# Reordering steps 0 and 1 of a fused recurrent and mixture-of-experts layer on one core

## Chip, cores and metric

The kernel runs on one core of one Trainium2 chip. The metric is the device time of one execution in microseconds (us): 181.39 us before the change, the median of three runs (181.14 to 181.59). The profiled execution is another one, of 181.99 us, and its span, which the times in the trace count from, is 180.2 us.

## What is computed

The reference is one layer on 4 sequences of 256 tokens with 256 channels, 1024 tokens in all:

```python
xn = _layernorm(x, axis=-1)
s = _L0_attn_ref(xn, ...)             # the recurrent branch
g = _silu(_L0_ffn_ref(xn, ...))       # the experts
x = x + s * g

# recurrent branch
zxbcdt = u @ W_in.T                   # z (512), x (512) with B and C (64 each), dt (4)
dt = softplus(dt + dt_bias)
xBC = silu(conv over 4 tokens of xBC + b_conv)
Y = scan over time with decay exp(-exp(A_log) * dt), plus x * D
y = rmsnorm(Y * silu(z)) * norm_w
s = y @ W_out.T

# experts: 8, each with 256 slots; every token goes to its best two
h = gelu(disp @ fc1_w + fc1_b)        # per expert 256 x 256 by 256 x 1024
eo = h @ fc2_w + fc2_b                # per expert 256 x 1024 by 1024 x 256
y[token] += gate * eo[slot]
```

## The kernel before

Each engine has a program of its own, written out by hand, and waits for the others through counting semaphores. What an engine does next is thus fixed by the order of its program: an instruction whose input is late also holds back all that stands behind it on that engine. The same holds for SP, which issues most of the DMAs: a wait there holds back every later transfer.

After the layer norm, the router and the projection of z, the program runs in eight steps, one for each expert `e`. The parts that this case is about:

- **Inputs of an expert.** POOL gathers the rows of the expert's tokens from DRAM into `slots` (`gather`, L487). SP turns them by DMA into `slots_t` (`turn_slots`, L358); for expert 0 PE turns them. SP loads the weights `w1` into one of two buffers (`load_w1`, L345) and `w2` into one of three.
- **Split weights.** The first matrix of an expert is multiplied in three half-precision products. For that ACT squares and sums the weights (`square_w1`, L551), PE adds the sums over the partitions by a product with ones into bank 0 (`weight_squares`, L1278), DVE makes a scale from that in four tiny instructions (`scales`, L929 to L908), ACT writes the high half (`high_w1`, L570) and DVE the low half (`low_w1`, L979). The high half overwrites the place where the squares went, and the load of `w1` for expert e+2 waits until `low_w1(e)` has read the buffer.
- **Expert.** `fc1` (L1313, 48 products of 128x256 in half precision, eight tiles in four banks), `gelus` (ACT, L635, eight tiles), `fc2` in two halves (L1338, eight full-precision products each), `expert_rows` (DVE, L1075, two instructions), a scatter by POOL (L508). In PE's program `fc1(e + 1)` stands ahead of `fc2(e)`. A tile of `fc1` from the fifth on waits for the gelu four tiles back; the first two tiles of `fc1(e)` wait for `expert_rows(e - 2)`, since they share its banks.
- **Projection and convolution.** The projection of x, B and C has ten pieces `project_x(j)` (L1217, six half-precision products of 128x512 each) in three banks. ACT multiplies a piece with the last tap (`first_tap`, L597), DVE adds the other three taps from the same bank (`convolve`, L994, three instructions), and ACT takes the silu (`conv_silu`, L604). `project_x(j)` waits for the convolution of piece j-3, which frees its bank. Pieces 5 to 9 need the turned rows of the second half of the tokens, four DMA transposes (`turn_xn(1)`, L382).
- **Function tables.** Gelu and silu need different tables on ACT. The tiny activation on `nothing` only draws the load of the gelu table ahead.
- **Scan.** DVE builds decay products in `mix` (`scan_mix(0)`, L1030 and L1032, eight instructions) from `decays`, which comes through DRAM: `decay_t` is stored (L396), then loaded back on all partitions (L362).

The names that follow are of step 0 (`e == 0` in each loop) and step 1. In step 0 PE runs `fc1(1)`, `project_x(5)` and `(6)`, half of `fc2(0)`, `project_x(7)`, the other half, `project_x(8)` and `(9)`; in step 1 `fc1(2)`, the two halves of `fc2(1)` and `channels(0)` (L1351 to L1359), and then comes `fc1(3)`.

Of the kernel before, what the change touches and what calls it, by code (L numbers as in the profile page):

```python
# [11 lines left out]
ACT = mybir.ActivationFunctionType  # L12
# [12 lines left out]
def layer(nc, x, w_in_t, w_small, head_params, channel_params, w_out_t,  # L25
# [9 lines left out]
    FT = HIDDEN // P  # L35
# [22 lines left out]
    with ExitStack() as ctx:  # L58
# [192 lines left out]
        w1_split = sem("w1_split")  # L251
# [91 lines left out]
        def _(sp):  # L343
# [46 lines left out]
                             ).then_inc(xn_stored, 16)  # L390
            turn_xn(0)
            sp.dma_start(wout[:, :, :], w_out_t.rearrange("(h p) d -> p h d", p=P)).then_inc(wout_loaded, 16)
            sp.wait_ge(w1_split, 1)
            load_w1(2)
            sp.wait_ge(decay_t_ready, 1)
            sp.dma_start(decay_dram, decay_t[:, :]).then_inc(decay_stored, 16)  # L396
            turn_slots(1)
            turn_xn(1)
            sp.wait_ge(w1_split, 2)
            load_w1(3)  # L400
# [124 lines left out]
        def _(act):  # L525
# [147 lines left out]
                A.activation(moe_s[:, t, :], moe[:, t, :], ACT.Silu).then_inc(moe_silu, 1)  # L673

            gelus(0)
            square_w1(2)
            first_tap(3)
            first_tap(4)
            for e in range(E):
                if e in (2, 3, 5):  # L680
                    copy_x((e - 1) // 2)
                if e == 3:
                    copy_s(0)
                if e + 1 < E:
                    gelus(e + 1)
                if e == 2:
                    bias_rows(2)
                if e == 0:
                    act.wait_ge(moe_cleared, 16 * TOKENS // (4 * P))
                    act.wait_ge(gates_known, 1)  # L690
                    bias_rows(0)
                if e == 1:
                    square_w1(3)
                    scale_wout()
                if e + 2 < E:
                    high_w1(e + 2)
                if e + 1 in SPLIT:
                    high_w2(e + 1)
                if e == 0:
                    first_tap(5)  # L700
                    first_tap(6)
                    conv_silu(0)
                    conv_silu(1)
                    first_tap(7)
                    for j in range(2, 5):
                        conv_silu(j)
                    first_tap(8)
                    first_tap(9)
                    A.activation(nothing[:, 1:2], nothing[:, 0:1], ACT.Gelu)
                if e == 1:  # L710
                    bias_rows(1)
                if 1 <= e and e + 3 < E:
                    square_w1(e + 3)
                if e + 2 in SPLIT:
                    square_w2(e + 2)
                if e == 3:
                    bias_rows(3)
                if 3 <= e and e + 1 < E:
                    bias_rows(e + 1)
                if e == 2:  # L720
                    for j in range(5, NX):
                        conv_silu(j)
                    A.activation(nothing[:, 1:2], nothing[:, 0:1], ACT.Gelu)
                    square_g(0)
                if e in (3, 5):
                    square_g(e // 2)
# [7 lines left out]
        def _(dve):  # L734
# [387 lines left out]
            for e in range(E):  # L1122
# [4 lines left out]
                    finish_mix(b)  # L1127
                if e == 3:
                    sum_heads(0)
                if e + 2 < E:  # L1130
                    scales(e + 2)
                elif e == E - 2:
                    last_scales()
# [6 lines left out]
                if e + 2 < E:  # L1140
                    low_w1(e + 2)
                if e == 0:
                    convolve([5])
                    convolve([6])
                if e == 2:
                    scan_mix(1)
# [29 lines left out]
        def _(pe):  # L1176
# [141 lines left out]
            def fc2(e, h):  # L1318
# [8 lines left out]
                    pe.wait_ge(eo_ready, (e - 1) * CH + h + 1)  # L1327
                dst, rows = bank[FC1_BANKS[h]][:, 0:DM], slice(h * P, (h + 1) * P)
                for f in range(FT):
                    if e in SPLIT:  # L1330
                        if f % 2 == 0:
                            pe.wait_ge(hid_split, (splits_to(e) - 1) * FT // 2 + f // 2 + 1)
                        for a, b in PRODUCTS:
                            last = T.matmul(dst, hids[:, a, f, rows], w2s[:, b, f, :],  # L1334
                                            start=(f == 0 and (a, b) == PRODUCTS[0]),
                                            stop=(f == FT - 1 and (a, b) == PRODUCTS[-1]))
                    else:
                        last = T.matmul(dst, hid[:, e % 2, f, rows], w2[:, e % 3, f, :],  # L1338
                                        start=(f == 0), stop=(f == FT - 1))
# [77 lines left out]
            for e in range(E):  # L1417
                if e + 1 < E:
                    fc1(e + 1, range(CH))
                    if e not in (1, 3):  # L1420
                        weight_squares(e + 2)
                    if e in (4, 6):
                        row_sums(e // 2 - 1)
                    fc1(e + 1, range(CH, FT))
                    if e == 3:
                        weight_squares(5)
                if e == 0:
                    project_x(5)
                    project_x(6)
                if e in (2, 3, 5):  # L1430
                    mixed((e - 1) // 2)
                fc2(e, 0)
                if e == 0:
                    project_x(7)
                if e == 1:
                    weight_squares(3)
                if e == 3:
                    row_sums(0)
                fc2(e, 1)
# [47 lines left out]
```

## Time and profile before

| | |
|---|---|
| median of three runs | 181.39 us |
| profiled execution, its time | 181.99 us |
| its span | 180.2 us |
| PE busy with products | 171.2 us (95%) |
| DVE busy | 134.8 us (75%) |
| ACT busy | 132.8 us (74%) |
| POOL busy | 59.9 us (33%) |
| granted clock of PE | full in all 40 slices |

PE is busy nearly all the time, and the idle rest is made of short gaps, of which several lie between 40 and 80 us, in steps 0 and 1. Busy time of PE is modelled: two groups that follow each other without a gap overlap in it by some 0.16 us. A gap in the list below stands in brackets, with what ended it.

### The profile page before, as it was taken

How to read it: one execution, taken by the hardware profiler on the slowest of the kernel's cores; microseconds unless marked ns; L12 is line 12 of the kernel's file. 1: busy time of each engine (PE TensorE's matmuls, PEld its weight loads, DVE VectorE, ACT ScalarE, POOL GpSimd, SP SyncE). 2: the span in 40 equal slices, each digit the busy share in tenths (PEclk: the TensorE clock that was granted, in tenths of full speed). 3: DMA queues.
4: the chain of work that ended last, by engine and by line, in shares of the span. 5: the costliest groups of instructions: out<-in, count | busy, mean ns of one | idle time of the engine just before them, and what ended most of it. 6: DMA issues, size and time to landing. Idle time of an engine off the chain costs nothing.

```text
span 180.2 us, 3180 instructions
## 1 busy us (share of the span) xinstructions
PE 171.2 (95%) x1113; PEld 138.4 (77%) x1113; DVE 134.8 (75%) x324; ACT 132.8 (74%) x221; POOL 59.9 (33%) x70
## 2 busy tenths in 40 slices
PE   5899989998999999999999999999999999999992
PEld 6767445584857678889888898888899888889781
DVE  0783999899929799390997067699967889896685
ACT  2257799989898589999989899489799467071150
POOL 7198004730300077133038012600280330336050
PEclk9999999999999999999999999999999999999999
DMA  4899996464899999899979943995392280052546
GB/s 142 283 419 408 374 159 179 139 254 87 155 314 302 163 376 210 233 314 307 162 216 286 289 60 68 283 274 165 105 246 29 68 223 0 2 57 33 120 158 218
DMA packets 34896, 35.50 MB, mean 197 GB/s; under 512 B 14040, under 2 KB 30912, under 8 KB 34880
## 3 DMA queue, kind: packets, MB, share of 16 engines
q1 hardware_dynamic: 30944, 30.83, 61.5%
q0 software_dynamic: 3072, 4.14, 15.2%
q10 hardware_dynamic: 864, 0.33, 0.9%
q8 instruction: 9, 0.15, 0.4%
q14 instruction: 7, 0.06, 0.1%
HBM read 26.94 MB, written 5.26 MB: 179 GB/s over the span
## 4 chain that ended last, share of the span: by engine, by line
PE 60%; DVE 12%; DMA 11%; issue 7%; ACT 4%; POOL 2%; SPq 1%; POOLq 0%; DVEq 0%; ACTq 0%
PE bank L1338 21%; PE bank L1313 19%; PE bank L1217 4%; DMA slots<-xn_rows,gather_i 3%; PE bank L1368 3%; PE bank L1334 3%; DMA x_sb<-x 2%; DMA moe_rows<-eo,row_i 2%; DMA w<-moe_rows 2%; PE bank L1381 2%; POOL slots L487 2%; PE bank L1188 2%; DVE hid L888 2%; PE bank L1369 1%; DMA slots_t<-slots 1%
## 5 line engine op out<-in xcount | busy, mean ns | idle before, releaser
L1313 PE MATMUL bank<-slots_t,w1s 128*128 128x256 f16 x384 | 44.3, 273 | 1.0 <-DMA slots_t<-slots 0.5
L508 POOL DMA_INDIRECT moe_rows<-eo,row_i x16 | 27.5, 1721 | 47.1 <-DVE eo L1075 44.3
L1338 PE MATMUL bank<-w,hid 128*128 128x256 f32 x192 | 43.1, 380 | 0.0
L1313 PEld LDWEIGHTS bank<-slots_t,w1s 128*128 128x128 f16 x384 | 37.2, 99 | 7.2 <-DMA slots_t<-slots 1.0
L635 ACT ACTIVATE hid<-bank,b,fc_back 128x256 f32<-128x256 f32 x64 | 34.8, 572 | 10.0 <-PE bank L1313 6.7
L1338 PEld LDWEIGHTS bank<-w,hid 128*128 128x128 f32 x192 | 35.9, 190 | 4.8
L487 POOL DMA_INDIRECT slots<-xn_rows,gather_i x16 | 17.9, 1118 | 51.6 <-DMA slots_t<-slots 41.5
L979 DVE SCALAR_TENSOR_TENSOR w1s<-w,to_half,w1s 128x2048 f16<-128x2048 f32 x8 | 18.7, 2344 | 5.7 <-ACT w1s L570 5.7
L994 DVE SCALAR_TENSOR_TENSOR conv<-bank,taps,conv 128x510 f32<-128x510 f32 (+2 forms) x30 | 21.8, 744 | 0.9
L570 ACT ACTIVATE w1s<-w,to_half 128x2048 f16<-128x2048 f32 x8 | 16.1, 2008 | 0.6 <-DVEq L939 0.6
L551 ACT ACTIVATE w1s<-w 128x2048 f16<-128x2048 f32 x8 | 15.2, 1895 | 0.0
L1234 PE MATMUL bank<-xn_t,win 128*128 128x512 f32 x32 | 14.8, 602 | 0.0
L1217 PE MATMUL bank<-x_sb,w 128*128 128x512 f16 x60 | 13.9, 379 | 0.4 <-issue 0.4
L646 ACT ACTIVATE xn_t<-bank,dt_sb 128x128 f32<-128x128 f32 x32 | 8.6, 377 | 6.4 <-PE bank L1359 6.4
L1217 PEld LDWEIGHTS bank<-x_sb,w 128*128 128x128 f16 x60 | 5.7, 98 | 7.2 <-issue 1.0
L1334 PE MATMUL bank<-win,x_sb 128*128 128x256 f16 x96 | 10.8, 273 | 0.0
L1030 DVE TENSOR_TENSOR_SCAN mix<-decays,ident_row 128x256 f32<-128x256 f32 x16 | 10.7, 668 | 0.0
L1334 PEld LDWEIGHTS bank<-win,x_sb 128*128 128x128 f16 x96 | 9.4, 98 | 1.1
L1234 PEld LDWEIGHTS bank<-xn_t,win 128*128 128x128 f32 x32 | 5.7, 190 | 5.6 <-issue 5.6
L1368 PE MATMUL bank<-mix,xn_t 128*128 128x256 f32 x32 | 9.6, 383 | 0.0
L597 ACT ACTIVATE conv<-bank,taps 128x512 f32<-128x512 f32 x10 | 6.5, 680 | 3.1 <-PE bank L1217 3.1
L1075 DVE SCALAR_TENSOR_TENSOR eo<-bank,slot_gate,eo 128x256 f32<-128x256 f32 x12 | 5.5, 476 | 4.4 <-PE bank L1338 3.8
(203 smaller groups left out, 260.4 us busy)
## 6 DMA issues: line engine op xcount, KB each, us to landing
w<-fc_w SPq DMA_DIRECT2D x16, 1024.0 KB, 7.1
decays<-decay_rows SPq DMA_DIRECT2D x4, 512.0 KB, 5.7
x_sb<-x SPq DMA_DIRECT2D x2, 512.0 KB, 5.8
moe_rows<-eo SPq DMA_DIRECT2D x2, 512.0 KB, 12.4
b<-fc_b SPq DMA_DIRECT2D x8, 128.0 KB, 8.1
xn_rows<-xh SPq DMA_DIRECT2D x2, 512.0 KB, 8.2
w<-x SPq DMA_DIRECT2D x1, 1024.0 KB, 5.6
w<-moe_rows SPq DMA_DIRECT2D x4, 256.0 KB, 3.3
```

The source lines that it names most:

```text
L487: G.indirect_dma_start(out=slots[:, e % 2, h, :], out_offset=None, in_=xn_dram, in_offset=bass.IndirectOffsetOnAxis(ap=gather_i[:, h, e:e ...
L508: G.indirect_dma_start(out=moe_dram, out_offset=bass.IndirectOffsetOnAxis(ap=row_i[:, h, e:e + 1].bitcast(U32), axis=0), in_=eo[:, u, h, : ...
L551: A.activation(junk, w1[:, e % 2, :, :].rearrange("p k f -> p (k f)"), ACT.Square, accum_out=squares[:, e + 1:e + 2]).then_inc(w1_squared, 1)
L570: A.activation(w1s[:, e % 2, 0, :, :].rearrange("p k f -> p (k f)"), w1[:, e % 2, :, :].rearrange("p k f -> p (k f)"), ACT.Copy, scale=to_ ...
L635: A.activation(hid[:, e % 2, f, :], bank[FC1_BANKS[f % NB1]][:, 0:CAP], ACT.Gelu, bias=b1[:, e, f:f + 1], scale=fc1_back[:, e + 1:e + 2]). ...
L979: V.scalar_tensor_tensor(w1s[:, e % 2, 1, :, :].rearrange("p k f -> p (k f)"), w1[:, e % 2, :, :].rearrange("p k f -> p (k f)"), to_half[: ...
L994: V.scalar_tensor_tensor(acc[:, :, d:], src[:, :, 0:SEQ - d], tap(m, TAPS - 1 - d), acc[:, :, d:], ALU.mult, ALU.add).then_inc(conv_steps ...
L1217: last = T.matmul(bank[X_BANK[j % 3]][:, :], win16[:, a, k, m * P:(m + 1) * P], xn16_t[:, b, k, n * SPAN:(n + 1) * SPAN], start=(k == 0 an ...
L1234: last = T.matmul(bank[Z_BANK[j]][:, :], win[:, k, c:c + P], xn_t[:, k, n * SPAN:(n + 1) * SPAN], start=(k == 0), stop=(k == KD - 1))
L1313: last = T.matmul(dst, w1s[:, e % 2, a, k, f * P:(f + 1) * P], slots_t[:, e % 2, b, k, :], start=(k == 0 and (a, b) == PRODUCTS[0]), stop= ...
L1334: last = T.matmul(dst, hids[:, a, f, rows], w2s[:, b, f, :], start=(f == 0 and (a, b) == PRODUCTS[0]), stop=(f == FT - 1 and (a, b) == PRO ...
L1338: last = T.matmul(dst, hid[:, e % 2, f, rows], w2[:, e % 3, f, :], start=(f == 0), stop=(f == FT - 1))
```

## The change

Within the programs of the engines for steps 0 and 1, these things change place. No instruction is added or left out.

- **SP:** the store of `decay_t` and `turn_slots(1)` now stand ahead of `load_w1(2)`.
- **ACT:** `square_w1(2)` goes from ahead of `gelus(1)` to behind it; `first_tap(5)` and `first_tap(6)` go ahead of `high_w1(2)`; the load of the gelu table goes ahead of `first_tap(8)` and `first_tap(9)`.
- **DVE:** `convolve([5])` goes ahead of `scales(2)`.
- **PE:** the small product `weight_squares(2)` goes from inside `fc1(1)` to behind `project_x(6)`; `weight_squares(3)` goes from between the halves of `fc2(1)` to ahead of the last two products of the first half.

```diff
@@ sync @@
             turn_xn(0)
             sp.dma_start(wout[:, :, :], w_out_t.rearrange("(h p) d -> p h d", p=P)).then_inc(wout_loaded, 16)
-            sp.wait_ge(w1_split, 1)
-            load_w1(2)
             sp.wait_ge(decay_t_ready, 1)
             sp.dma_start(decay_dram, decay_t[:, :]).then_inc(decay_stored, 16)
             turn_slots(1)
+            sp.wait_ge(w1_split, 1)
+            load_w1(2)
             turn_xn(1)
@@ scalar @@
             gelus(0)
-            square_w1(2)
             first_tap(3)
             first_tap(4)
             for e in range(E):
@@
                 if e == 0:
+                    square_w1(2)
+                    first_tap(5)
                     act.wait_ge(moe_cleared, 16 * TOKENS // (4 * P))
                     act.wait_ge(gates_known, 1)
                     bias_rows(0)
+                    first_tap(6)
@@
                 if e == 0:
-                    first_tap(5)
-                    first_tap(6)
                     conv_silu(0)
                     conv_silu(1)
                     first_tap(7)
                     for j in range(2, 5):
                         conv_silu(j)
+                    A.activation(nothing[:, 1:2], nothing[:, 0:1], ACT.Gelu)
                     first_tap(8)
                     first_tap(9)
-                    A.activation(nothing[:, 1:2], nothing[:, 0:1], ACT.Gelu)
@@ vector @@
+                if e == 0:
+                    convolve([5])
                 if e + 2 < E:
                     scales(e + 2)
@@
                 if e == 0:
-                    convolve([5])
                     convolve([6])
@@ tensor, fc2 @@
                 for f in range(FT):
+                    if (e, h, f) == (1, 0, FT - 2):
+                        weight_squares(3)
@@ tensor, steps @@
-                    if e not in (1, 3):
+                    if e not in (0, 1, 3):
                         weight_squares(e + 2)
@@
                 if e == 0:
                     project_x(5)
                     project_x(6)
+                    weight_squares(2)
@@
                 fc2(e, 0)
                 if e == 0:
                     project_x(7)
-                if e == 1:
-                    weight_squares(3)
```

ACT's program around `gelus(1)`, as the difference of the two orders (`L635` is a gelu, `L551` the squares, `L597` a first tap, `L655` the bias rows, `L570` the high half, `L604` a silu):

```order
 L635 ACTIVATE hid<-bank,b,fc_back 128x256 [waits fc1_psum] x7
-L551 ACTIVATE w1s,squares<-w 128x2048 [waits w1_loaded0]
 L597 ACTIVATE conv<-bank,taps 128x512 [waits proj_psum,taps_ready] x2
 L635 ACTIVATE hid<-bank,b,fc_back 128x256 [waits fc1_psum,scales_ready]
 L635 ACTIVATE hid<-bank,b,fc_back 128x256 [waits fc1_psum] x7
+L551 ACTIVATE w1s,squares<-w 128x2048 [waits w1_loaded0]
+L597 ACTIVATE conv<-bank,taps 128x512 [waits proj_psum,taps_ready]
 L655 ACTIVATE eo<-b,slot_gate 128x256 [waits b2_loaded0,gates_known,moe_cleared]
 L655 ACTIVATE eo<-b,slot_gate 128x256
+L597 ACTIVATE conv<-bank,taps 128x512 [waits proj_psum,taps_ready]
 L570 ACTIVATE w1s<-w,to_half 128x2048 [waits w1_squared,scales_ready]
-L597 ACTIVATE conv<-bank,taps 128x512 [waits proj_psum,taps_ready] x2
```

The squares of expert 2 and both first taps now stand between the last gelu of expert 1 and the high half of expert 2.

DVE's program behind `convolve([4])` (`L994` is a convolution instruction, `L929` to `L908` are the scales, `L979` is the low half):

```order
-L929 TENSOR_SCALAR sums<-bank,b_total 128x1 [waits sums_psum,gates_known]
+L994 SCALAR_TENSOR_TENSOR conv<-bank,taps,conv 128x2x255 [waits tap_ready,gates_known]
+L994 SCALAR_TENSOR_TENSOR conv<-bank,taps,conv 128x2x254 [waits conv_steps]
+L994 SCALAR_TENSOR_TENSOR conv<-bank,taps,conv 128x2x253 [waits conv_steps]
+L929 TENSOR_SCALAR sums<-bank,b_total 128x1 [waits sums_psum]
 L933 TENSOR_SCALAR exps<-sums 128x1 [waits dve_steps,sums_read]
 L908 TENSOR_SCALAR to_half<-exps 128x1 [waits dve_steps]
 L908 TENSOR_SCALAR fc_back<-exps 128x1
 L979 SCALAR_TENSOR_TENSOR w1s<-w,to_half,w1s 128x2048 [waits dve_steps,w1_high]
```

The convolution of piece 5 now precedes the scales that ACT's high half waits for.

SP's program behind the load of `wout` (`L345` is a load of `w1`, `L358` and `L382` are DMA transposes):

```order
 L392 DMA wout<-w_out_t 128x4x256
-L345 DMA w<-fc_w 128x2x1024 [waits w1_split]
-L396 DMA decay_rows<-decay_t 32x128 [waits decay_t_ready]
+L394 DMA decay_rows<-decay_t 32x128 [waits decay_t_ready]
 L358 DMA_TRANSPOSE slots_t<-slots 128x4x128 [waits slots_loaded1]
 L358 DMA_TRANSPOSE slots_t<-slots 128x4x128
+L345 DMA w<-fc_w 128x2x1024 [waits w1_split]
 L382 DMA_TRANSPOSE x_sb<-xh 128x4x128 x4
 L345 DMA w<-fc_w 128x2x1024 [waits w1_split]
```

The load of expert 2's weights now stands behind the wait for the gathered rows of expert 1, and directly ahead of the four transposes of the second token half.

## Rows read from the trace of the kernel before

**Rows 1.** The chain that ended last, 34 to 76 us: start, length, what.

```profile
34.27 5.91 DMA slots<-xn_rows,gather_i
...
41.44 2.56 DMA slots_t<-slots
...
73.55 2.01 ACT w1s L570
```

**Rows 2.** PE's timeline, 44 to 80 us: start, length, instructions [idle before, releaser].

```profile
44.04 1.48 PE L1313 MATMUL bank<-slots_t,w1s 128*128 128x256 f16 x12 [0.48 <-DMA slots_t<-slots]
...
45.50 4.09 PE L1313 MATMUL bank<-slots_t,w1s 128*128 128x256 f16 x36
50.03 2.75 PE L1217 MATMUL bank<-x_sb,w 128*128 128x512 f16 x12 [0.44 <-issue]
...
60.82 2.75 PE L1217 MATMUL bank<-x_sb,w 128*128 128x512 f16 x12
63.41 2.78 PE L1313 MATMUL bank<-slots_t,w1s 128*128 128x256 f16 x24
66.40 2.79 PE L1313 MATMUL bank<-slots_t,w1s 128*128 128x256 f16 x24 [0.21 <-ACT hid L635]
...
78.48 1.47 PE L1313 MATMUL bank<-slots_t,w1s 128*128 128x256 f16 x12 [0.28 <-DVE eo L1075]
```

**Rows 3.** SP's timeline, 33 to 49 us: DMA issues.

```profile
33.11 0.37 SPq L345 DMA_DIRECT2D w<-fc_w  x1
...
42.75 5.21 SPq L382 DMA_TRANSPOSE x_sb<-xh  x4
48.00 0.58 SPq L345 DMA_DIRECT2D w<-fc_w  x1
```

**Rows 4.** DMA issues of 28:31, 33:34, 45:46 and 50:51 us: last number us to landing.

```profile
slots<-xn_rows,gather_i POOLq DMA_INDIRECT x2, 2.9
...
w<-fc_w SPq DMA_DIRECT2D x1, 1024.0 KB, 4.9
...
x_sb<-xh SPq DMA_TRANSPOSE x2, 2.7
...
slots_t<-slots SPq DMA_TRANSPOSE x1, 10.6
```

**Rows 5.** ACT's timeline, 41 to 70 us.

```profile
41.47 1.90 ACT L551 ACTIVATE w1s<-w 128x2048 f16<-128x2048 f32 x1
...
50.10 0.89 ACT L655 ACTIVATE eo<-b,slot_gate 128x256 f32<-128x256 f32 x2
...
54.05 1.28 ACT L604 ACT_TABLE_LOAD   x1
...
56.65 0.72 ACT L604 ACTIVATE xc<-conv,chan 128x512 f32<-128x512 f32 x1 [0.58 <-ACT bc L604]
...
58.24 1.93 ACT L604 ACTIVATE xc<-conv,chan 128x512 f32<-128x512 f32 x3
...
64.40 1.28 ACT L709 ACT_TABLE_LOAD   x1
...
65.80 4.00 ACT L635 ACTIVATE hid<-bank,b,fc_back 128x256 f32<-128x256 f32 x8
```

**Rows 6.** DVE's timeline, 52 to 79 us.

```profile
52.91 2.35 DVE L979 SCALAR_TENSOR_TENSOR w1s<-w,to_half,w1s 128x2048 f16<-128x2048 f32 x1 [3.60 <-ACT w1s L570]
55.18 4.52 DVE L994 SCALAR_TENSOR_TENSOR conv<-bank,taps,conv 128x510 f32<-128x510 f32 x6
...
68.07 0.68 DVE L1030 TENSOR_TENSOR_SCAN mix<-decays,ident_row 128x256 f32<-128x256 f32 x1
...
72.81 0.22 DVE L929 TENSOR_SCALAR sums<-bank,b_total 128x1 f32<-128x1 f32 x1 [1.01 <-PE bank L1278]
...
77.86 0.87 DVE L1075 SCALAR_TENSOR_TENSOR eo<-bank,slot_gate,eo 128x256 f32<-128x256 f32 x2
```

**Rows 7.** The page's costliest groups: first taps, count | busy us, mean ns | idle before.

```profile
L597 ACT ACTIVATE conv<-bank,taps 128x512 f32<-128x512 f32 x10 | 6.5, 680 | 3.1 <-PE bank L1217 3.1
```

## The prediction

> **What bounds the kernel now.** I read the chain of waits first. From the moment expert 1's gathered rows land to step 3 it is almost all PE; where it leaves PE, it names who is late: the gather and the turning of expert 1's slots [rows 1], and in step 1 the scales of expert 3, the high half on ACT and the low half on DVE. PE's timeline says what these cost: idle gaps of 0.48 us at 44.04 (slots not turned), 0.44 us at 50.03, 0.21 us at 66.40 (first gelu of expert 2 late, behind a table load) and 0.28 us at 78.48, where `fc1(3)` waits for `expert_rows(1)` [rows 2]. The gap at 50.03 is put down to issue; the wait of that instruction which can have been last is for the second half's turned rows, issued from 42.75 to 47.96 [rows 3] with 2.7 us to landing [rows 4]. Then the programs of ACT and DVE in order of time, because the change moves work there: what stands on DVE between `convolve([4])` and the scales of expert 3? It waits 3.60 us for the high half at 52.91 and 1.01 us for PE's squares at 72.81 [rows 6]. All that is moved lies ahead of 78.48. Behind it the programs are as before, so the question is one: when does `fc1(3)` start?
>
> **SP and the DMAs.** Expert 1's last gather lands 5.91 us after 34.27 [rows 1], beside the load of `w1(2)`, issued at 33.11 [rows 3] and landed 4.9 us later [rows 4], at 38.0. With the load out of the way I give that gather the 2.9 us that two earlier ones took [rows 4]: landed at about 37.2. Two transposes follow, 1.26 us to the second issue (40.18 to 41.44) and 2.56 us from there to landing [rows 1]: turned at some 41.0 instead of 44.0. PE is ready 0.48 us before 44.04, at 43.56, so this gap goes for any landing of the gather from 2.9 to 5.3 us. Back to back a group starts some 0.16 us before the modelled end of the last one (60.82 + 2.75 = 63.57 against 63.41 [rows 2]), so `fc1(1)` starts at 43.40.
>
> The load of `w1(2)` goes out at about 39.8 and, at 4.9 us, lands at 44.7. Its reader on ACT comes at 49.3, so that costs nothing. The turned rows of the second half are queued behind it. Their four issues take 5.21 us [rows 3], from about 40.2 to 45.4. In quiet the last would land 2.7 us after its own start at 44.1, at 46.8. If none moves before the load is through, and each then takes as long as its issue, 1.3 us, it is 44.7 + 5.2 = 49.9. I take the middle, 48.4; PE wants them at 48.64, and waits of up to half a microsecond here end in a wait that comes later anyway (at `project_x(9)`, below). The next load, 48.00 before [rows 3], and all behind it go out some 2.5 us earlier. The decay store goes earlier too; its reader `scan_mix(0)` comes at 68. These two cost and give nothing.
>
> **PE to 61 us.** `fc1(1)` took 44.04 to 49.59 with 0.14 us of squares inside. From 43.40, without them, it ends at 48.80. `project_x(5)` starts at 48.64 instead of 50.03. Two pieces take 2.59 us (60.82 to 63.41 [rows 2]): 51.23. Here `weight_squares(2)` now waits for ACT's squares.
>
> **ACT and DVE, the long way.** The first instruction behind `gelus(1)` started at 50.10 [rows 5]; with `fc1(1)` ending 0.79 us earlier it starts at 49.31. It is now `square_w1(2)`: 1.89 us to the next instruction, 1.99 us with the read of its sum [rows 5]. So the sum is there at 51.30, PE's small product passes at about 51.36, and `fc2(0)` starts at 51.50. PE's lead is then 1.12 us. Onward on the path that I hold to be the slowest:
>
> - `first_tap(5)`: 51.20 + 0.68 [rows 7] = 51.88. Piece 5 itself is done at 48.64 + 1.46 = 50.1.
> - `convolve([5])`: 51.93 + 2.22 = 54.15 (six instructions take 4.52 us, less 0.08 of overlap with the next, so 0.74 each [rows 6]).
> - `scales(2)`: 0.74 us, from 72.81 to the high half at 73.55 [rows 6, 1]: 54.89. Before, it had ended ahead of 52.91, 4 us sooner.
> - `high_w1(2)`: 2.01 us [rows 1], 56.90. `low_w1(2)`: 2.27 us to the next instruction (52.91 to 55.18 [rows 6]), 59.18.
> - `convolve([6])`: 61.40. `expert_rows(0)`: 0.87 us less the overlap, 0.79 [rows 6]: 62.19. `convolve([7])`: 64.41.
> - `convolve([8])` needs `first_tap(8)`. ACT: the silu table from 56.90; 2.60 us to the second silu (54.05 to 56.65 [rows 5]), 59.50; that silu and `first_tap(7)`, 0.6 us each (three silus take 1.93 us, of which the last has 0.72 [rows 5]), 60.70; three silus, 62.63; gelu table and `nothing`, 1.40 us (64.40 to 65.80 [rows 5]), 64.03; the tap, 64.71. DVE waits 0.3 us.
> - `convolve([8])` and `([9])`: 4.43 us, 69.18. `scan_mix(0)`: 68.07 to 71.80 before (72.81 less 1.01 of idle [rows 6]), 3.7 us: 72.9.
>
> `scales(3)` can thus start at **72.9**, against 72.81 before. The reorder removes 3.60 us of waiting at 52.91, but puts in 3.2 us ahead of `convolve([5])` (DVE's wait before began at 52.91 − 3.60 = 49.31 and the scales took 0.7 us, so piece 4 is through at 48.65; from there to 51.93) and 2.0 us ahead of `low_w1(2)`: DVE ends step 0 some 1.1 us later, and it had 1.01 us to spare.
>
> **Back to PE.** With a lead of 1.12 us `project_x(9)` would start at 60.82 + 1.29 − 1.12 = 60.99. It needs the bank that `convolve([6])` frees at 61.45. The lead shrinks to 0.66 us. `fc1(2)`: 62.75 instead of 63.41. `gelus(2)` waits for `first_tap(9)` on ACT: 64.03 + 0.57 + 0.57 (a tap of 0.68 less the overlap), so 65.17 instead of 65.80 [rows 5]; PE's fifth tile goes 0.60 us after that, 65.77, instead of 66.40 [rows 2]. The table load no longer stands between the last tap and the gelus, but ACT comes to it later. `square_w1(3)` is through 1.99 us after the gelus, at 65.17 + 3.90 + 1.99 = 71.06, and the moved `weight_squares(3)` is done by 71.3, ahead of DVE at 72.9: its move gives nothing. PE then reaches `fc1(3)` at 78.20 − 0.64 + 0.1 = 77.65. But scales, high half, low half and `expert_rows(1)` follow `scales(3)` as before, 5.67 us to PE's restart: 72.9 + 5.67 = 78.5. The 0.28 us gap [rows 2] grows to 0.9 us.
>
> **Sum.** −0.48 and −0.44, with 0.16 us of overlap regained at each, and −0.14 for the squares moved out: −1.39 at `project_x(5)`. +0.14 for the squares and +0.13 for the wait for their sum: −1.12 at `fc2(0)`; +0.46 for `project_x(9)` (−0.66); +0.02 at the gelu (−0.64); +0.1 at the squares; +0.6 at `fc1(3)`. Rounded, 0 to +0.1 us. The profiled execution would read 182.05 of 181.99; against the median, which is 0.6 us lower, **181.4 us**.
>
> **A page against the rows.** Rows first: a transpose issued at 50.72, behind 2.6 MB of loads from SP (two of 1024 KB, one of 512, one of 128), took 10.6 us to land; one in quiet took 2.7 [rows 4]. The Trainium skill, "DMA: Bandwidth & Descriptors", on HWDGE ordering, "Queues, rings and completion order", says that SP owns one queue row and that on each DMA engine the descriptors of it are consumed in ring order. By that the turned rows move only after `w1(2)`, which gives the late end of my bounds, 49.9 at most; if they could pass the load, it is 46.8. The sum would be 0.2 us more by the rule's worst and nothing less without it. That it speaks against putting the load directly ahead of the transposes is the slower rival below.
>
> **Rivals.**
> - *PE's lead survives (faster).* If DVE's path is shorter than summed (`gelus(1)` done sooner, no wait at `convolve([8])`), each 0.1 us comes through, until PE itself is last: 78.48 − 77.65 = 0.83 us, 180.6 us. For it: every gap on PE's timeline that the change aims at does close. Against it: the pieces of the path are rows that hardly vary, and DVE had only 1.01 us to spare. It counts as over 0.3% only if the path is 0.55 us shorter than I sum. Chance 0.26.
> - *Turned rows late (slower).* One mechanism: the four transposes behind 1 MB. It decides from 49.7 on, for then piece 5 (1.46 us) is done after 51.20 and `first_tap(5)` moves, and with it the whole path one for one. The bounds per transpose are 2.7 and 10.6 us from issue [rows 4]; the slow one had 2.6 MB ahead of it, here 1 MB is. At 49.9, above, it would cost 0.2 us; at 50.8, which is 40.2 + 10.6, 1.1 us or 182.5. Were that the first transpose alone, with three more at 1.3 us, it would be 54.7 and 5 us more, 186.4; a queue 2.6 times as long isn't this one, so I leave that end out. Chance 0.24, with any other lengthening of the path beyond 0.55 us in it.
> - *Nothing of it is late.* DVE is off by under 0.5 us: 180.9 to 181.9, my forecast. Chance 0.50.
>
> **Numbers.** 0.3%, 0.54 us, is about what a measurement of this kernel tells from no change. The forecast's own range is 180.9 to 181.9. Taking in the faster end at 180.6 less the spread of runs (0.25 us) gives 180.4; on the slower side 182.5 takes in turned rows at 50.8.
>
> **What would show it.** In the profile after: no gap at 44; `project_x(5)` by 48.9; DVE idle about 3 us ahead of `convolve([5])` and 2 us ahead of `low_w1(2)`; a short PE gap ahead of `project_x(9)`; `scales(3)` at 72.9 right behind the scan, with no idle time; a PE gap of 0.9 us ahead of `fc1(3)` at 78.5. I am wrong if `scales(3)` starts before 72.3 or after 73.4, or if anything behind 78.5 keeps a distance other than before.

## The result and the profile after

The changed kernel took **182.93 us** (median of 5 runs, 182.51 to 186.49) beside 181.59 us of the kernel before (5 runs, 181.14 to 181.86) on the same chip: a ratio of **1.0067, 95% interval 1.0036 to 1.0098**. It is slower, and outside the range that was forecast. A median here counts all executions of a kernel, while a ratio leaves out those more than 1.5% above the fastest: the 186.49, and five of the twelve of e12 below. The profiled execution took 183.27 us (span 181.5) against 181.99 (180.2) before, so 1.3 us are to be found in it.

PE's timeline of the changed kernel, columns as in [rows 2]:

```profile
35.36 5.40 PE L1314 MATMUL bank<-slots_t,w1s 128*128 128x256 f16 x48
40.60 2.75 PE L1218 MATMUL bank<-x_sb,w 128*128 128x512 f16 x12
43.19 5.40 PE L1314 MATMUL bank<-slots_t,w1s 128*128 128x256 f16 x48
50.90 2.75 PE L1218 MATMUL bank<-x_sb,w 128*128 128x512 f16 x12 [2.31 <-issue]
...
64.50 5.43 PE L1314 MATMUL bank<-slots_t,w1s 128*128 128x256 f16 x48
...
79.79 1.47 PE L1314 MATMUL bank<-slots_t,w1s 128*128 128x256 f16 x12 [0.57 <-DVE eo L1075]
```

Two of the four gaps of [rows 2] are closed: `fc1(1)` follows without one at 43.19, and so does the first gelu's reader in `fc1(2)`. The one ahead of `project_x(5)` has grown from 0.44 to 2.31 us, and it starts at 50.90 where the forecast had 48.64. This gap is put down to issue, as it was before. The one ahead of `fc1(3)` has grown from 0.28 to 0.57 us. `fc1(3)` starts at 79.79 instead of 78.48, 1.31 us later, and the last DVE instruction ends the two kernels 1.29 us apart (178.95 and 177.66): behind `fc1(3)` nothing changed, as forecast. `fc1(0)` starts 0.20 us earlier here (35.36 against 35.56), ahead of all that was moved. Counted from it, `fc1(3)` comes after 44.43 us against 42.92, so steps 0 and 1 lost 1.5 us. This distance is used below to compare profiles whose starts differ.

What does the first instruction of `project_x(5)` wait for? SP's timeline of the changed kernel, and the DMA issue of 45:46 us (last number: us to landing, as in [rows 4]):

```profile
36.91 2.50 SPq L358 DMA_TRANSPOSE slots_t<-slots  x2
39.46 0.58 SPq L345 DMA_DIRECT2D w<-fc_w  x1
40.08 5.49 SPq L382 DMA_TRANSPOSE x_sb<-xh  x4
45.61 0.69 SPq L345 DMA_DIRECT2D w<-fc_w  x1
```

```profile
x_sb<-xh SPq DMA_TRANSPOSE x1, 6.6
```

The four issues stand where I put them (40.08 to 45.57, forecast 40.2 to 45.4), but the last transpose lands 6.6 us after its issue at about 44.2, at 50.8; `project_x(5)` starts 0.1 us later. POOL's timeline shows what else runs there:

```profile
41.58 1.20 POOL L487 DMA_INDIRECT slots<-xn_rows,gather_i  x1 [3.90 <-DMA slots_t<-slots]
43.08 1.00 POOL L487 DMA_INDIRECT slots<-xn_rows,gather_i  x1 [0.30 <-issue]
```

This is `gather(3)`, which waits for the slots of expert 1 to be turned. Before, it started 3.2 us later:

```profile
44.75 1.00 POOL L487 DMA_INDIRECT slots<-xn_rows,gather_i  x1 [6.88 <-DMA slots_t<-slots]
```

The windows of the changed kernel (length, busy time and instructions of PE, of its weight loads, of DVE, ACT and POOL, then granted clock, DMA share, GB/s) show the stretch between the load's landing and the rows':

```profile
45.00:46.00 1.00, 1.00 (x11) 0.90 (x10) 0.96 (x2) 0.83 (x2) 0.00 (x0) 1.00 1.47 194
46.00:47.00 1.00, 1.00 (x11) 0.90 (x10) 0.99 (x2) 0.90 (x2) 0.00 (x0) 1.00 0.83 57
47.00:48.00 1.00, 1.00 (x12) 0.89 (x10) 0.94 (x2) 0.82 (x3) 0.00 (x0) 1.00 0.84 76
```

`w1(2)` was through at 45.6 (39.5 + 6.1 us). The DMA engines then stay busy for 0.83 of their time and move only 57 and 76 GB/s. The profile splits this by queue; in 46:48 us (packets, MB, share of the 16 engines' time):

```profile
q0 software_dynamic: 26, 0.09, 62.4%
q1 hardware_dynamic: 205, 0.05, 21.1%
```

`q0` carries the gather here: with `gather(3)` held back (e4 below) it has no line in this stretch. `q1` carries what SP issues. So 26 packets of the gather take three times as much of the engines' time as 205 small packets of the transposes. By estimate from the row (0.624 of 2 us on 16 engines, over 26) a packet of the gather takes 0.8 us.

ACT and DVE show how the late rows run on:

```profile
52.46 0.69 ACT L597 ACTIVATE conv<-bank,taps 128x512 f32<-128x512 f32 x1 [1.37 <-PE bank L1218]
...
66.53 4.02 ACT L635 ACTIVATE hid<-bank,b,fc_back 128x256 f32<-128x256 f32 x8
```

```profile
53.25 2.31 DVE L994 SCALAR_TENSOR_TENSOR conv<-bank,taps,conv 128x510 f32<-128x510 f32 x3 [4.70 <-ACT conv L597]
...
58.25 2.35 DVE L979 SCALAR_TENSOR_TENSOR w1s<-w,to_half,w1s 128x2048 f16<-128x2048 f32 x1 [2.13 <-ACT w1s L570]
...
66.09 4.53 DVE L994 SCALAR_TENSOR_TENSOR conv<-bank,taps,conv 128x510 f32<-128x510 f32 x6 [0.27 <-ACT conv L597]
...
74.14 0.20 DVE L929 TENSOR_SCALAR sums<-bank,b_total 128x1 f32<-128x1 f32 x1
```

ACT is through with the squares at 51.08 and then waits 1.37 us for piece 5. `first_tap(5)` starts at 52.46 instead of 51.20, and everything behind it is late by the same 1.25 us: `scales(3)` at 74.14 instead of 72.9.

### The profile page after: what moved, and what is told of

It reads as the page before. It is cut to its first block, busy times and chain, and to the rows that moved or that the text cites. A ratio compares the mean times of both kernels' runs of the same rounds, so it can differ in the third digit from the quotient of the medians.

```text
span 181.5 us, 3180 instructions
## 1 busy us (share of the span) xinstructions
PE 171.8 (95%) x1113; PEld 139.4 (77%) x1113; DVE 134.5 (74%) x324; ACT 133.1 (73%) x221; POOL 61.4 (34%) x70
## 4 chain that ended last, share of the span: by engine, by line
PE 62%; DVE 16%; issue 8%; ACT 6%; DMA 4%; POOL 1%; SPq 0%; ACTq 0%; DVEq 0%; POOLq 0%
PE bank L1314 20%; PE bank L1341 15%; PE bank L1218 4%; PE bank L1182 4%; DVE conv L994 3%; PE bank L1235 3%; PE bank L1371 3%; PE bank L1337 3%; DVE mix L1030 3%; ACT w1s L570 2%; DMA w<-moe_rows 2%; DMA moe_rows<-eo,row_i 2%; PE bank L1384 2%; PE bank L1189 2%; DVE hid L888 2%
## 5 line engine op out<-in xcount | busy, mean ns | idle before, releaser
L635 ACT ACTIVATE hid<-bank,b,fc_back 128x256 f32<-128x256 f32 x64 | 34.9, 575 | 9.5 <-PE bank L1314 6.1
L487 POOL DMA_INDIRECT slots<-xn_rows,gather_i x16 | 19.8, 1237 | 49.4 <-DMA slots_t<-slots 39.3
L994 DVE SCALAR_TENSOR_TENSOR conv<-bank,taps,conv 128x510 f32<-128x510 f32 (+2 forms) x30 | 22.0, 744 | 5.8 <-ACT conv L597 5.1
L979 DVE SCALAR_TENSOR_TENSOR w1s<-w,to_half,w1s 128x2048 f16<-128x2048 f32 x8 | 18.8, 2344 | 4.3 <-ACT w1s L570 4.3
L570 ACT ACTIVATE w1s<-w,to_half 128x2048 f16<-128x2048 f32 x8 | 16.1, 2010 | 2.9 <-DVEq L939 2.8
L551 ACT ACTIVATE w1s<-w 128x2048 f16<-128x2048 f32 x8 | 15.2, 1895 | 0.0
L597 ACT ACTIVATE conv<-bank,taps 128x512 f32<-128x512 f32 x10 | 6.6, 679 | 2.8 <-PE bank L1218 2.8
L1053 DVE SCALAR_TENSOR_TENSOR xh<-xc,heads,bank 128x256 f32<-128x256 f32 x8 | 3.5, 475 | 6.8 <-PE bank L1372 6.8
```

The lines of the kernel that those rows point to most:

```text
L487: G.indirect_dma_start(out=slots[:, e % 2, h, :], out_offset=None, in_=xn_dram, in_offset=bass.IndirectOffsetOnAxis(ap=gather_i[:, h, e:e ...
L570: A.activation(w1s[:, e % 2, 0, :, :].rearrange("p k f -> p (k f)"), w1[:, e % 2, :, :].rearrange("p k f -> p (k f)"), ACT.Copy, scale=to_ ...
L635: A.activation(hid[:, e % 2, f, :], bank[FC1_BANKS[f % NB1]][:, 0:CAP], ACT.Gelu, bias=b1[:, e, f:f + 1], scale=fc1_back[:, e + 1:e + 2]). ...
L979: V.scalar_tensor_tensor(w1s[:, e % 2, 1, :, :].rearrange("p k f -> p (k f)"), w1[:, e % 2, :, :].rearrange("p k f -> p (k f)"), to_half[: ...
L994: V.scalar_tensor_tensor(acc[:, :, d:], src[:, :, 0:SEQ - d], tap(m, TAPS - 1 - d), acc[:, :, d:], ALU.mult, ALU.add).then_inc(conv_steps ...
```

## The experiments

Two theories, called **Q** and **P** where an expectation names them. Q: the turned rows land late, behind `w1(2)`, and the path through ACT and DVE is as I summed it. P: that path itself, the new order on ACT and DVE, costs more than summed. From e4 on there is a third, **G**: `gather(3)`, which now runs beside the load and the transposes, stretches them. "The change" below is the changed kernel. No kernel leaves out part of the computation.

**e1_sp_undone**: the change with SP's order of before.

```
+            sp.wait_ge(w1_split, 1)
+            load_w1(2)
             sp.wait_ge(decay_t_ready, 1)
             sp.dma_start(decay_dram, decay_t[:, :]).then_inc(decay_stored, 16)
             turn_slots(1)
-            sp.wait_ge(w1_split, 1)
-            load_w1(2)
             turn_xn(1)
```

> The change with SP's order as before: the load of w1(2) first, then the decay store, the turned slots, the turned rows. Theory Q (the rows of the second token half land late, because 1 MB is ahead of them in SP's queue): they land at about 49.8 us as before, project_x(5) starts near 49.9 instead of 50.9, but the slots' gap at 44 is back and with it gelus(1) and square_w1(2) end 0.65 us later than summed, at 51.85; first_tap(5) starts at 51.9 instead of 52.46, fc1(3) at 79.2. Time 0.4% over before, 182.3, some 0.5 us faster than the change. Theory P (the loss lies in the new order of ACT and DVE itself, the late rows don't matter): as the change, 182.9.

Measured: 182.59 us, ratio 1.0064 [1.0032, 1.0095]. The transposes land 2.5 to 3.5 us after their issue, but `fc1(1)` waits 0.99 us for its slots, `project_x(5)` starts at 49.88, `first_tap(5)` at 52.10, and DVE waits 4.39 us ahead of `convolve([5])`. The time lies between what Q and P said, 0.3 us from each, and decides nothing; the rows do. Rows from PE:

```profile
44.30 5.41 PE L1314 MATMUL bank<-slots_t,w1s 128*128 128x256 f16 x48 [0.99 <-DMA slots_t<-slots]
49.88 2.75 PE L1218 MATMUL bank<-x_sb,w 128*128 128x512 f16 x12 [0.17 <-issue]
...
79.44 1.47 PE L1314 MATMUL bank<-slots_t,w1s 128*128 128x256 f16 x12 [0.56 <-DVE eo L1075]
```

From `first_tap(5)` to `scales(3)` (73.79) are 21.69 us, the summed 21.7. Without PE's lead from SP's order the new order of ACT and DVE costs 1 us; the runs below show that with it the order only breaks even.

**e2_sp_alone**: the kernel before with SP's new order only (the SP part of the diff of the change).

> The kernel before with only SP's new order. square_w1(2) still stands ahead of gelus(1) and has to wait for w1(2), which lands at 45.6 instead of 38: gelus(1) starts near 48.7 instead of 45.0, fc1(1) stops for squares and gelus and ends at about 52, project_x(5) starts 1.9 us later than before. Time about 183.3, 0.9% over before, by both theories; if it were no slower than the change itself, moving square_w1(2) behind the gelus would not be needed for the SP order.

Measured: 185.63 us, 1.0252 [1.0193, 1.031]. The mechanism held: ACT, whose `square_w1(2)` still stands ahead of `first_tap(3)`, waits 4.09 us for the load, and PE 2.94 us for ACT. The size was off by 2.3 us. PE's row behind the wait, and the windows behind it:

```profile
47.57 0.35 PE L1278 MATMUL bank<-squares,ones 128*128 128x1 f32 x2 [2.94 <-ACT w1s L551]
```

```profile
48.00:49.00 1.00, 1.00 (x9) 0.77 (x7) 0.94 (x2) 1.00 (x3) 0.00 (x0) 0.67 0.97 389
49.00:50.00 1.00, 1.00 (x6) 0.68 (x5) 0.96 (x2) 0.94 (x3) 0.00 (x0) 0.50 1.01 397
50.00:51.00 1.00, 1.00 (x6) 0.73 (x5) 0.99 (x2) 0.56 (x1) 0.00 (x0) 0.50 1.06 377
51.00:52.00 1.00, 1.00 (x8) 0.71 (x7) 0.94 (x2) 0.56 (x1) 0.00 (x0) 0.62 1.03 254
```

The granted clock (the number ahead of the DMA share) is at 0.50, 1.2 GHz, from about 48.3 to 51.7. Over these four windows that is 4 − (0.67 + 0.50 + 0.50 + 0.62) = 1.71 us of lost clock. So this wait on PE cost more than its own length. Here the last row transpose took only 4.2 us, with the load ahead of it and `gather(3)` beside it at 41.97.

**e3_rows_first**: the change with the rows turned directly behind the decay store, in place of behind the load.

```
             sp.dma_start(decay_dram, decay_t[:, :]).then_inc(decay_stored, 16)
+            turn_xn(1)
             turn_slots(1)
             sp.wait_ge(w1_split, 1)
             load_w1(2)
-            turn_xn(1)
```

> The change with the four transposes of the second token half right behind the decay store, ahead of the slots of expert 1 and of w1(2). Theory Q: rows landed by 37, project_x(5) starts at 48.4 right behind fc1(1), first_tap(5) at 51.0 right behind square_w1(2), scales(3) at 72.7, fc1(3) at 78.4; the time falls to that of before within 0.2 us, 181.4. Theory P: stays at 182.9.

Measured: 181.84 us, 1.0026 [1.0003, 1.0049]: 0.4 us above what was expected, but of the loss of the change no more than the smaller part is left. `project_x(5)` follows `fc1(1)` with no gap (44.17 and 49.41), `fc1(3)` has a gap of 0.56 us and comes 42.95 us after `fc1(0)`.

**e4_gather_held**: the change, with POOL waiting for the turned rows ahead of `gather(3)`. SP's order, the load included, stays.

```
             gather(2)
+            pool.wait_ge(xn_turned[1], 16 * HALF)
             gather(3)
```

> The change with POOL's gather(3) held until the turned rows have landed. Theory G (gather(3), which now runs at 41.6 beside the load and the transposes, is what stretches them from my 48.4 to 50.8): rows land by 49.3, first_tap(5) at about 51.1, time near 181.6. Theory Q without G (only the 1 MB ahead and the pace of the transposes): rows land at 50 or later, time 182.3 to 182.9.

Measured: 181.86 us, 1.003 [0.9998, 1.0061]. Rows of PE, of DVE, and the DMA issue of 44:45 us with the queues of 46:48 us:

```profile
48.38 2.75 PE L1219 MATMUL bank<-x_sb,w 128*128 128x512 f16 x12
...
78.26 1.47 PE L1315 MATMUL bank<-slots_t,w1s 128*128 128x256 f16 x12 [0.56 <-DVE eo L1076]
```

```profile
51.72 2.31 DVE L995 SCALAR_TENSOR_TENSOR conv<-bank,taps,conv 128x510 f32<-128x510 f32 x3 [3.22 <-ACT conv L598]
56.72 2.35 DVE L980 SCALAR_TENSOR_TENSOR w1s<-w,to_half,w1s 128x2048 f16<-128x2048 f32 x1 [2.13 <-ACT w1s L571]
```

```profile
x_sb<-xh SPq DMA_TRANSPOSE x1, 4.0
```

```profile
q1 hardware_dynamic: 969, 0.47, 98.2%
```

With one gather held back the last transpose takes 4.0 us behind the same load and lands at about 47.9, inside my bounds and 0.5 us ahead of my middle, and SP's queue has the engines to itself. `project_x(5)` has no gap, and the path of the forecast stands: `convolve([5])` 51.72 (51.93), waits of 3.22 (3.2) and 2.13 (2.0) us, `scales(3)` 72.61 (72.9), PE's gap at `fc1(3)` 0.56 (0.9, so this one was 0.3 too long). P falls with e3 and e4.

**e11_held_again**: the same kernel once more, on another chip.

> The change with gather(3) held until the turned rows have landed, in more rounds beside the change. Theory G: no slower than before by more than 0.1%, and 0.5 us or more faster than the change in this job. Without G: equal to the change.

Measured: 181.83 us, 1.0016 [0.9994, 1.0037], and 10 of its 11 single times lie between 181.60 and 182.04. `fc1(3)` starts 42.96 us after `fc1(0)` (78.19 less 35.23), against 42.92 before: in the profile the change with its rows on time is worth the sum of the prediction, 0 to +0.1 us. The medians of e3, e4 and e11 lie 0.2 us above those of the kernel before, and e3's interval leaves out 1; where the rest of that lies was not traced.

**e5_change_again** and **e12_change_third**: the changed kernel itself, on the chips of the later runs.

> The change itself once more, for a second profile and beside the other kernels of this job. Theory G (gather(3) beside the transposes stretches them, each time): rows of the second half land at 50 to 51 again, project_x(5) at 50.9, 182.9. If the stretching is a matter of chance: rows land by 48.6 in this profile, as they did beside gather(3) where only SP's order was changed, and single times are spread between 181.8 and 183.3.

> The change a third time, 182.7 to 182.9, ratio about 1.005; the rows land 1.5 us or more later after their last issue than with gather(3) held (4.0 us there) by theory G.

Measured: 182.76 us, 1.0038 [1.0012, 1.0064], and 184.25 us, 1.0075 [1.0038, 1.0112]. Both are slower than the kernel before, as in the first measurement. The single times say more: e5 had three at 181.56 to 181.82, five at 182.55 to 183.26 and two above; e12 had three at 181.68 to 181.78, two at 182.7 and seven at 184.14 to 184.78, where e11 on the same chip hardly varied. The profiled execution of e12 is one of the 181.7: its row transposes took 6.6, 6.4, 6.1 and 4.9 us, less than the 5.5 that G expected for the last. PE waited only 0.44 us, and that cost nothing: `fc1(3)` starts 42.95 us after `fc1(0)`. Rows of PE in e12, and its queues in 46:48 us:

```profile
48.88 2.75 PE L1218 MATMUL bank<-x_sb,w 128*128 128x512 f16 x12 [0.44 <-issue]
...
78.16 1.47 PE L1314 MATMUL bank<-slots_t,w1s 128*128 128x256 f16 x12 [0.57 <-DVE eo L1075]
```

```profile
q1 hardware_dynamic: 1087, 0.26, 67.0%
q0 software_dynamic: 81, 0.20, 26.4%
```

The gather is there too, but its 81 packets take an estimated 0.1 us each. In the profile of e5, which starts `fc1(0)` 1.1 us later than the profile after (36.43), the last transpose took 5.7 us, PE waited 1.25 us, and `fc1(3)` came 43.37 us after `fc1(0)`; in its 46:48 us 48 packets of the gather take 56% of the engines' time. So the loss isn't a fixed one: the same program has its rows anywhere from 48.8 (e12) to 50.8 (the profile after), and they are the later, the longer the gather's packets take.

**e6_load_behind**: the change with the load behind the rows. Does the gather alone slow them?

```
             turn_slots(1)
+            turn_xn(1)
             sp.wait_ge(w1_split, 1)
             load_w1(2)
-            turn_xn(1)
```

> The change with the load of w1(2) behind the turned rows. Theory Q: with nothing ahead of them the four transposes land 2.7 to 3.5 us after their issue, by about 47, with gather(3) beside them; w1(2) then lands at about 50.5, square_w1(2) waits for it, first_tap(5) starts at about 52.5, and the time is that of the change, 182.9. Theory G alone: the transposes land 5 us or more after their issue though nothing is ahead of them.

Measured: 183.98 us (2 runs), 1.0128 [1.007, 1.0187]. The rows took 2.5 to 3.5 us to land, with `gather(3)` at 41.28 beside them, and `project_x(5)` starts at 48.28 with no gap. The gather without the load ahead doesn't make the rows late. The time is 1.1 us above what was expected. The load now is the late one: issued at 44.5, it takes 7.0 us, and ACT's squares and PE wait for it.

```profile
53.69 0.35 PE L1279 MATMUL bank<-squares,ones 128*128 128x1 f32 x2 [2.66 <-ACT w1s L551]
```

```profile
54.00:56.00 2.00, 2.00 (x9) 1.69 (x9) 1.70 (x3) 1.50 (x4) 0.00 (x0) 0.76 1.01 292
56.00:58.00 2.00, 2.00 (x6) 1.61 (x5) 1.03 (x5) 0.81 (x1) 0.00 (x0) 0.50 1.79 334
58.00:60.00 2.00, 2.00 (x10) 1.22 (x9) 0.77 (x1) 1.98 (x2) 0.00 (x0) 0.88 1.60 100
```

Again the clock falls after the wait, which had no place in what was expected.

**e7_table_and_sum**, run twice (again as **e10_table_and_sum_again**): the kernel before with the two small moves of the change alone, the gelu table ahead of the last two taps and `weight_squares(3)` two products earlier.

```
+                    A.activation(nothing[:, 1:2], nothing[:, 0:1], ACT.Gelu)
                     first_tap(8)
                     first_tap(9)
-                    A.activation(nothing[:, 1:2], nothing[:, 0:1], ACT.Gelu)
...
                 for f in range(FT):
+                    if (e, h, f) == (1, 0, FT - 2):
+                        weight_squares(3)
```

> The kernel before with two parts of the change alone: the gelu table loaded ahead of first_tap(8), and weight_squares(3) two products earlier. Theory Q (the path through ACT and DVE decides when fc1(3) starts, not the gaps of PE): gelus(2) starts at 64.4 instead of 65.8, scales(3) right behind the scan at 71.8 instead of 72.81, fc1(3) held by PE itself at about 77.7; 0.7 us faster than before, ratio 0.996. Theory P (these two give nothing either): as before, 1.000.

> The table and the small sum alone, in more rounds: 0.5 to 0.7 us faster than before, ratio 0.997, by theory Q; 1.000 by theory P.

Measured: 181.12 us, 0.9987 [0.9953, 1.0021], and 181.17 us, 0.9995 [0.9972, 1.0018]. The medians are 0.5 and 0.4 us below those of the kernel before (181.63 and 181.60), but neither interval leaves out 1: on the times this is inconclusive. In the profile of e7 the gaps at `gelus(2)` and at `fc1(3)` are gone and `fc1(3)` starts 42.18 us after `fc1(0)`, 0.74 us less than before. DVE goes from the scan to `scales(3)` (71.29) with no wait, where it waited 1.01 us before. Neither of the two moves was run alone, so which of them brings this isn't shown.

**e8_load_timed**: e7 with the load of `w1(2)` behind the decay store, still ahead of the slots, and held until `fc1(0)` has filled its first bank.

```
-            sp.wait_ge(w1_split, 1)
-            load_w1(2)
             sp.wait_ge(decay_t_ready, 1)
             sp.dma_start(decay_dram, decay_t[:, :]).then_inc(decay_stored, 16)
+            sp.wait_ge(w1_split, 1)
+            sp.wait_ge(fc1_psum, 1)
+            load_w1(2)
             turn_slots(1)
             turn_xn(1)
```

> The kernel before with those two parts and another order on SP: decay store, then a wait for the first tile of fc1(0) (36.2 us), then the load of w1(2), the slots, the turned rows. ACT, DVE and PE keep the order of before otherwise. Theory Q: the gather lands in quiet at 37, w1(2) at about 41, in time for square_w1(2) ahead of gelus(1); slots turned by 42.5, rows by 47; fc1(1) starts at 43.4 and project_x(5) at 48.8; high_w1(2) no later than before; scales(3) at 70.6, fc1(3) at about 76.5; 2 us faster than before, ratio 0.989. If the slots behind the load land after 43.4, each us of that is lost from the gain.

Measured: 181.15 us, 0.9963 [0.9925, 1.0], single times from 179.95 to 183.65. A miss: issued at 37.22, `w1(2)` took 7.8 us, the slots behind it were turned at 46.5, and PE waited 2.23 us for them in the profiled execution, which was one of the long ones. There the move of the load by a few microseconds only moved the collision. The median is that of e7, so over e7 the move gained nothing.

**e9_rows_at_27**: e7 with the second half's rows turned directly behind the load of `wout`, where SP is idle.

```
             sp.dma_start(wout[:, :, :], w_out_t.rearrange("(h p) d -> p h d", p=P)).then_inc(wout_loaded, 16)
+            turn_xn(1)
             sp.wait_ge(w1_split, 1)
             load_w1(2)
...
             turn_slots(1)
-            turn_xn(1)
```

> The kernel before with the table and the small sum moved as in the change, and the four transposes of the second token half right behind the load of wout (at 27 us, when SP has nothing else to do), ahead of the load of w1(2). Theory Q: rows land by 35, the 0.44 us gap ahead of project_x(5) goes, the lead of PE reaches expert_rows(0) and the scan, scales(3) at about 71.3, fc1(3) at 77.1 instead of 78.48: 1.3 us faster than before, ratio 0.993, and 0.6 us faster than the table and the small sum alone. Against: the transposes run beside gather(0); if they delay it, turn_first_slots and everything behind it starts later, one for one.

Measured: **180.73 us, 0.9964 [0.994, 0.9988]**, faster than the kernel before, though by its ratio by half of what was expected (0.993). The two small moves alone had 181.17 us on the same chip (e10). SP and PE:

```profile
26.91 5.14 SPq L382 DMA_TRANSPOSE x_sb<-xh  x4
```

```profile
35.61 5.40 PE L1313 MATMUL bank<-slots_t,w1s 128*128 128x256 f16 x48
...
43.44 1.47 PE L1313 MATMUL bank<-slots_t,w1s 128*128 128x256 f16 x12
...
48.82 2.75 PE L1217 MATMUL bank<-x_sb,w 128*128 128x512 f16 x12
...
76.73 1.47 PE L1313 MATMUL bank<-slots_t,w1s 128*128 128x256 f16 x12
```

There is no gap ahead of `fc1(1)`, `project_x(5)` or `fc1(3)`, and `fc1(3)` starts 41.12 us after `fc1(0)`, 1.8 us less than before and 1.1 less than in e10 (42.20). The gaps ahead of `fc1(1)` and `project_x(5)`, which e7 and e10 still have, are gone by moving four DMA issues by 16 us on an idle queue, with DVE's order and all but the table load of ACT's left alone. Expert 1's last gather landed after 5.1 us here instead of 5.9; why isn't shown.

## Why the prediction was wrong

- **The step that failed** is the one on the second half's turned rows: "I take the middle, 48.4", between bounds of 46.8 and 49.9, with the wait for them put at nothing. They landed at 50.8, beyond both bounds, and set `first_tap(5)` 1.25 us late. From `fc1(0)` to `fc1(3)` that cost 1.5 us.
- **The terms in it.** The late bound was the load through at 44.7 and 5.2 us of transposes behind it; the middle left them 3.7 us. The load was through at 45.6: it took 6.1 us, not the 4.9 of [rows 4]. That part isn't the gather's, for in this place it took 5.8 to 6.0 us in e4 and e11 without the gather and in e2, e5 and e12 with it. From there to the last landing it was 5.2 us, against some 2.8 in e4 and e11.
- **What was missed in it.** I counted the change's effect on SP's queue and on the readers of what it loads, but not on POOL. Turning expert 1's slots earlier, the gain that I did count, releases `gather(3)`, and it moves from 44.75 to 41.58, into the load and the transposes. The runs separate the two, by the last transpose's time from issue to landing: load ahead without the gather, 4.0 us (4.2 in e11) and no rows late; gather without the load ahead, 3.5 us and no rows late (e6); both, 6.6, 5.7 and 4.9 us in the three profiled executions of the change, and 4.2 in e2. In these four the gather's queue takes 62, 56, 26 and 19% of the engines' time in 46:48 us, in the same order.
- **The rival "turned rows late"** was what happened, in direction and place, though its one mechanism was the load and not the gather. It said 1.1 us, or 182.5, for rows at 50.8, and at 50.8 the profile lost 1.3 us (1.5 counted from `fc1(0)`, whose start 0.2 us earlier makes the rows later by as much). I gave it 0.24, since its own condition, 49.7, lay close to the end of bounds that held no gather. The condition stood. With `fc1(0)` put at the 35.56 of the kernel before, e12's rows landed at 49.1 and cost nothing, and e5's at 49.9 and cost some 0.4 us. The other 0.4 us to the median of 182.93 are these 0.2 and the offset from the profiled execution to the median: 0.6 us before, 0.34 here (183.27 less 182.93).
- **The order in SP's queue.** The load was through at 45.6 and all four transposes landed behind it, the first at 47.2. The Trainium skill, "DMA: Bandwidth & Descriptors", "Queues, rings and completion order", says that on each DMA engine the descriptors of SP's row are consumed in ring order; the trace agrees. That gave the right order and not the delay, for the gather comes from another queue than SP's. The rows above show how the engines' time was split between the two; why a packet of the gather took 0.8 us in one execution and 0.1 in another, no run here shows.
- **What held.** `fc1(1)` at 43.19 with no gap (43.40); `square_w1(2)` at 49.09 (49.31); the distance from `first_tap(5)` to `scales(3)`, 21.68 us (21.7), and from there to PE's restart, 5.65 us (5.67); the DVE waits of e4 and e11; and the result of the sum: in e11's profile 42.96 us from `fc1(0)` to `fc1(3)` against 42.92, and +0.2 us in its median. Of its terms, PE's lead at `fc1(2)` was 0.4 us and not 0.66 (e4: 27.42 us behind `fc1(0)`, before: 27.85), so the gap at `fc1(3)` was shorter; as DVE sets that start, it changed nothing. The PE lead is spent on ACT and DVE as forecast: their new order takes DVE's spare 1.01 us and 0.1 more. "PE's lead survives" is wrong in e4 and e11, which have the lead and no profit.
- **Each part of the change alone.** SP's order needs `square_w1(2)` moved away (e2, +4.0 us). The order on ACT and DVE needs SP's lead (e1, +1.0 us). Together with rows on time they come to nothing or slightly less (+0.2 us in e3, e4 and e11, in e3 with 1 just outside the interval). The table load and the early sum point to a gain of about half a microsecond, inconclusive by their times.

What stays open is what makes the gather's packets take so long in one execution and not in the next. Their long time alone doesn't tell whether they slow the transposes or are slowed with them; that the delay goes when the gather is held (e4, e11) speaks for the first. With it stays open why the rows' landing varies in the same program from 48.8 to 50.8 and how often it is late: e2 had load and gather together and landed its last row in 4.2 us. So the runs show that the delay needs both load and gather, and not that both always bring it. Also the seven executions of e12 at 184.5 weren't profiled. Their mean granted clock is 0.99 against 1.00 in the three short ones, so a longer wait of PE with a fall of the clock behind it, as in e2 and e6, would fit; it isn't shown.

## What to carry to other kernels

When a step is made earlier, list what its completion releases on the other queues, and cost that work at its new time, beside what runs there: here a gather that nobody wanted sooner made rows late that PE wanted at once. Bounds for a DMA that are taken from rows of another place need asking what else is active beside it: here both the load (6.1 us for 4.9) and the transposes were off. And before rearranging waits between engines that are both nearly full, look for a queue's idle stretch: four issues moved to one, with two small moves of the change (e9), brought what the moves on four engines did not.

## What the runs showed of the hardware

- **The granted clock fell after the two longest waits of PE in mid-kernel.** It was at 0.50 (1.2 GHz) for some 3.4 us after 2.94 us of idle time (e2) and after 2.66 us (e6), which lost some 1.7 us each. After 2.31 us (the profile after) and 2.23 us (e8) it stayed at 1.00. I had priced waits on PE at their own length.
- **The kernel before also has executions that are about 1 us longer.** Ten of the 85 beside e1 to e12 took 182.3 us or more; these have a mean clock of 0.989 to 0.991, and all others one of 0.996 or more. In the profile of e3, whose mean clock is 0.991, windows show where:

```profile
10.00:12.00 2.00, 2.00 (x15) 1.73 (x14) 1.63 (x10) 1.18 (x4) 1.84 (x5) 0.93 1.03 421
12.00:14.00 2.00, 2.00 (x3) 0.57 (x2) 0.81 (x2) 0.49 (x2) 1.92 (x5) 0.50 1.03 414
14.00:16.00 2.00, 1.87 (x12) 1.31 (x10) 0.00 (x0) 0.92 (x3) 1.84 (x5) 0.72 1.02 412
```

  Ahead of it PE had been idle for 0.89 us, up to 7.98; in the profiles of e5 and e8, which show the same fall, for 0.93 us up to 8.20 and 0.88 up to 8.01. In that of before the same wait lasts 0.64 us, up to 8.36, and the clock stays at full. `fc1(0)` starts 1.0 us later in e3 than in e4 (36.34 and 35.31). This lies ahead of all that the change touches. That the wait brings the fall isn't shown.
- **Busy DMA engines can move little.** They are 0.83 busy at 57 GB/s while the transposes and the gather share them (above), with three quarters of that busy time (62.4 of 83.5%) on 26 packets of the gather, and a 1 MB load takes 4.9 us in one place, 6.1 in the next and 7.8 in a third (e8).
